# Rounding w2 on GpSimd and reordering the prologue of a transformer block kernel

**Profile.** How to read it: one execution, slowest core, us unless ns; L and a number is a source line. 1 busy time by engine, 2 the same in 40 slices (tenths; PEclk the granted TensorE clock), 3 DMA queues, 4 the chain that set the end, 5 groups by cost and what they waited for, 6 DMA issues and landing times.

```text
span 607.3 us, 12200 instructions
## 1 busy us (share of the span) xinstructions
PE 591.5 (97%) x3898; PEld 527.7 (87%) x3898; DVE 524.2 (86%) x1342; ACT 385.5 (63%) x660; POOL 386.1 (64%) x553
## 2 busy tenths in 40 slices
PE   9999899999999999999999999999999999999995
PEld 7787798989989899998989989898998989897785
DVE  4896988878998889879898789987898898888997
ACT  6647758475776847667684775857477584714661
POOL 1505249185693957659395774939578394898483
PEclk9999999999999999999999999999999999999999
DMA  8400111102102030110302011020200101000002
GB/s 317 146 16 35 36 36 37 35 2 71 35 1 104 0 104 0 69 35 0 104 0 104 0 43 61 0 104 0 88 15 16 56 1 70 1 36 2 36 1 105
DMA packets 8673, 29.09 MB, mean 48 GB/s; under 512 B 1090, under 2 KB 1732, under 8 KB 8388
## 3 DMA queue, kind: packets, MB, share of 16 engines
q1 hardware_dynamic: 8352, 28.45, 13.4%
q10 hardware_dynamic: 292, 0.28, 0.1%
HBM read 20.33 MB, written 8.39 MB: 47 GB/s over the span
## 4 chain that ended last, share of the span: by engine, by line
PE 86%; DVE 8%; ACT 2%; issue 1%; POOL 1%; DMA 1%; POOLq 0%; DVEq 0%
PE F L626 17%; PE M L647 17%; PE M L561 14%; PE T L523 11%; PE T L602 7%; PE F L547 6%; PE T L590 5%; PE state L576 4%; PE T L534 2%; DVE g_lo L1183 2%; PE M L565 1%; DVE st L1102 1%; DVE abs_part L1236 1%; DMA xt_raw<-in_x_turned 1%; DVE y L1160 1%
## 5 line engine op out<-in xcount | busy, mean ns | idle before, releaser
L900 ACT ACTIVATE g<-F,b_all,step 128x512 f32<-128x512 f32 x128 | 99.5, 778 | 51.6 <-PE F L626 51.1
L1183 DVE SCALAR_TENSOR_TENSOR g_lo<-g,vec,g_hi 128x512 fp32r<-128x512 f32 x128 | 114.1, 894 | 19.9 <-ACT g_hi L905 19.0
L647 PE MATMUL M<-w_t,g_hi 128*128 128x256 f32 x496 | 124.8, 289 | 1.2 <-DVE g_lo L1183 0.6
L647 PE MATMUL M<-w_t,g_lo 128*128 128x256 f32 x496 | 121.5, 281 | 0.0
L626 PE MATMUL F<-at_hi,w_t 128*128 128x512 f32 x240 | 100.2, 417 | 0.5 <-ACT g L900 0.5
L647 PEld LDWEIGHTS M<-w_t,g_hi 128*128 128x128 f32 x496 | 93.3, 188 | 3.4 <-DVE g_lo L1183 1.0
L626 PE MATMUL F<-at_lo,w_t 128*128 128x512 f32 x240 | 95.0, 396 | 0.0
L647 PEld LDWEIGHTS M<-w_t,g_lo 128*128 128x128 f32 x496 | 93.6, 189 | 1.2
L444 POOL TENSOR_TENSOR r<-var,minus_half 128x4 f32<-128x4 f32 x16 | 16.7, 1045 | 118.2 <-DVE var L1136 118.2
L905 ACT ACTIVATE g_hi<-g,vec 128x512 fp32r<-128x512 f32 x128 | 89.7, 713 | 0.0
L1102 DVE BATCH_NORM_STATS2 st<-T 128x6 f32<-128x512 f32 x128 | 87.0, 686 | 1.1 <-PE T L523 1.1
(11 more groups left out here) (190 smaller groups left out, 1462.5 us busy)
## 6 DMA issues: line engine op xcount, KB each, us to landing
x_bo<-in_x SPq DMA_DIRECT2D x16, 512.0 KB, 3.3
xt_raw<-in_x_turned SPq DMA_DIRECT2D x15, 512.0 KB, 3.8
out<-y SPq DMA_DIRECT2D x15, 512.0 KB, 2.9
g<-in_w SPq DMA_DIRECT2D x2, 1024.0 KB, 8.8
xt_raw<-in_x_turned SPq DMA_DIRECT2D x2, 256.0 KB, 4.0
attn<-in_wkv SPq DMA_DIRECT2D x1, 512.0 KB, 5.0
y<-in_wq ACTq DMA_DIRECT2D x1, 256.0 KB, 4.0
y<-in_wo SPq DMA_DIRECT2D x1, 256.0 KB, 10.1
```

Of the source, the lines that this page charges most:

```text
L647: mm = pe.matmul(rows[:, 0:E], part[:, h.par, j, t * P:t * P + P], w2_t[:, j], start=(j == 0 and part is g_hi), stop=(j == HC - 1 and part ...
L900: act.activation(g[:, j], F[bank][:], ACT.Gelu, scale=step[:, 0:1], bias=b1_all[:, j:j + 1]).then_inc(gelu_made, 1)
L1183: dve.scalar_tensor_tensor(g_lo[:, h.par, j], g[:, j], vcol("g2", j), f32(g_hi[:, h.par, j]), ALU.mult, ALU.subtract).then_inc(g_lo_made, 1)
```

**Starting point.**

| | before |
|---|---|
| time, median of 3 (range) | 608.68 us (608.46 to 608.71) |
| profiled execution: time, span | 609.05 us, 607.3 us |
| busy: TensorE, VectorE, ScalarE, GpSimd | 591.5, 524.2, 385.5, 386.1 us |
| TensorE busy in 20 to 31.4 us | 9.54 of 11.40 us |
| TensorE busy in 31.4 to 52.5 us | 20.93 of 21.10 us |
| TensorE busy in 52.5 to 66 us | 12.00 of 13.50 us |
| TensorE busy in 66 to 100 us | 33.54 of 34.00 us |
| TensorE busy in each 80 us from 100 to 500 us | 79.94 to 80.00 us |
| mean granted TensorE clock, share of full | 0.998 |

**Reference program.**

```python
q = elu(x @ Wq.T + bq) + 1;  k = elu(x @ Wk.T + bk) + 1;  v = x @ Wv.T + bv      # 16 heads of 16
KV = einsum('bhsd,bhsm->bhmd', k, v)
Z = 1 / (einsum('bhsd,bhd->bhs', q, k.sum(2)) + 1e-6)
attn = einsum('bhsd,bhmd,bhs->bshm', q, KV, Z)
x = layernorm(x + attn @ Wo.T + bo)
def ternary_quant(w):                       # w1 is 1024 x 256, w2 is 256 x 1024
    scale = 1 / clip(mean(abs(w)), 1e-5)
    return clip(round(w * scale), -1, 1) / scale
h = gelu(layer_norm(x) @ ternary_quant(w1).T + b1)
x = layernorm(x + layer_norm(h) @ ternary_quant(w2).T + b2)
```

**Modification.** GpSimd rounds and clips w2 in 8 column blocks each (16 instructions), as soon as `quant` is there, and VectorE keeps only the last step, for which it waits. GpSimd's rows of half 1 are made in half 0. TensorE's abs-sum matmul moves from ahead of half 1's four key/value tiles to behind the second of them, and VectorE's steps from `mean_abs` on move behind key tile 1. The clip and the floor of w1 come later. In half 0, x's low part for half 3 comes ahead of all eight low parts of g instead of behind the third.

```diff
@@ GpSimd, prologue
             rows_plus_bo(Half(0))
-            rows_plus_bo(Half(1))
+            w2_blocks = [w2_raw[:, j * E:(j + 1) * E] for j in range(HC)]
+            pool.wait_ge(prep, PREP_QUANT)
+            for w in w2_blocks:
+                pool.tensor_scalar(w, w, quant[:, 1:2], ROUND, ALU.mult, ALU.add).then_inc(w2_rounded, 1)
+            for j, w in enumerate(w2_blocks):
+                pool.wait_ge(w2_rounded, j + 1)
+                pool.tensor_scalar(w, w, ROUND, 1.0, ALU.subtract, ALU.min).then_inc(w2_clipped, 1)
@@ GpSimd, half
+                if h.n == 0:
+                    rows_plus_bo(h.ahead(1))
                 if h.n < NH - 2:
                     rows_plus_bo(h.ahead(2))
@@ TensorE, prologue
-            pe.wait_ge(prep, PREP_ABS)
-            u, bank = tu.take()
-            pe.matmul(T[bank][:, 0:2], ones[:], abs_sum[:], start=True, stop=True).then_inc(t_filled, 1)
             for t in range(NT):
                 project_kv(t, mu, at_hi, at_lo)
+                if t == 1:
+                    pe.wait_ge(prep, PREP_ABS)
+                    u, bank = tu.take()
+                    pe.matmul(T[bank][:, 0:2], ones[:], abs_sum[:], start=True, stop=True).then_inc(t_filled, 1)
@@ VectorE, prologue
             make_q(Half(1), 1, fu)
+            make_k(Half(1), 0, mu)
+            make_k(Half(1), 1, mu)
             u, bank = tu.take()
...
             done(dve.reciprocal(step[:], quant[:]))
             round_w(0, w1_raw)
-            make_k(Half(1), 0, mu)
-            clip_w(w1_raw)
-            make_k(Half(1), 1, mu)
+            make_k(Half(1), 2, mu)
             dve.wait_ge(xt_loaded[0], 32)
             x_lo(Half(2), xt_hi, xt_lo)
-            make_k(Half(1), 2, mu)
             make_k(Half(1), 3, mu)
-            floor_w(w1_raw, w1_t[:].rearrange("p c h -> p (c h)"))
+            clip_w(w1_raw)
             dve.wait_ge(rows_loaded, 48)
             make_kv(Half(1))
+            floor_w(w1_raw, w1_t[:].rearrange("p c h -> p (c h)"))
...
             weight_lo(2, wo_raw, wo_hi[:], wo_lo[:])
-            round_w(1, w2_raw)
@@ VectorE, half
                 if i == 0:
+                    dve.wait_ge(w2_clipped, HC)
                     floor_w(w2_raw, w2_t[:].rearrange("p j e -> p (j e)"))
...
                 make_attn(h, tu, 0)
-                if h.n == 0:
-                    clip_w(w2_raw)
...
+                if h.n == 0:
+                    x_lo(h.ahead(3), xt_hi, xt_lo)
                 for j in range(HC):
...
-                    if j == 2 and h.n < NH - 3:
+                    if j == 2 and 1 <= h.n < NH - 3:
                         x_lo(h.ahead(3), xt_hi, xt_lo)
```

More of the change, by code:

```diff
@@ L255, in block_kernel @@
         consts_made = sem("consts_made")
+        w2_rounded = sem("w2_rounded")
+        w2_clipped = sem("w2_clipped")
         first_xt_loaded = sem("first_xt_loaded")
@@ L1274, in _ @@
             done(dve.reciprocal(quant[:], mean_abs[:]))
+            assert steps[0] == PREP_QUANT
             settled()
@@ L1512 @@
 PREP_ABS = 14
+PREP_QUANT = 15
 PREP_TERN1 = 21
-PREP_END = 26
-PREP_TERN2 = 28
-PREP_PICK = 30
+PREP_END = 24
+PREP_TERN2 = 26
+PREP_PICK = 28
 ROUND = 1.5 * 2 ** 23
```

**Effect.** The edit hardly moved the run time (-0.28%).

| | before | after |
|---|---|---|
| time, median (range), 8 runs each | 608.75 us (608.44 to 609.24) | 607.22 us (606.82 to 607.93) |
| ratio, 95% interval | | 0.9972 (0.9963 to 0.9982) |
| profiled execution's span | 607.3 us | 605.5 us |
| TensorE busy, 20 to 31.4 us | 9.54 of 11.40 us | 10.69 of 11.40 us |
| TensorE busy, 31.4 to 52.5 us | 20.93 of 21.10 us | 20.16 of 21.10 us |

The kernel is faster by 1.53 us, 0.28%, a little over half of the 2.8 us forecast. The three stretches say where to look: TensorE is better filled in the first and the third, and has a new hole in the second.

What follows compares the result with a forecast made beforehand. TensorE's matmuls bound the kernel from about 66 to 500 us; savings before that move the rest forward. 1.24 + 1.41 + 0.1 + 0.2 - 0.2, about 2.75 us, gave 605.9 us, 8 times in 10 within 604.9 to 607.1.

Steps and rivals of the forecast that it cites:

- x's low part leaves VectorE's full stretch: Half 0: x's low part, 1.76 us, moves into VectorE's 2.62 us wait for g_hi, removing TensorE's 1.41 us wait for a bank.
- The abs-sum matmul no longer stops TensorE: Prologue: two of half 1's key tiles run while TensorE waited 1.24 us for VectorE's sums; the 1.24 us counted as gained.
- the 0.2 us for VectorE's order: Prologue: w1's rounding before key tile 2 and x's low part before key tile 3 may hold the last state sum 0.2 us.
- GpSimd is done with w2 by 38 us, ahead of VectorE's floor: Prologue: sixteen GpSimd instructions from about 25.7 us take 9 to 12 us, ahead of the floor, itself about 1.3 us earlier.
- VectorE loses 2.5 us of w2's work: VectorE sheds w2's rounding and clip, 1.28 and 1.22 us; TensorE hardly waits there, so this alone brings about 0.1 us.
- A part of the 0.42 us at half 1's attention tiles: Behind the 1.41 us wait: moving x's low part perhaps also removes part of TensorE's 0.42 us there, summed as 0.2 us.
- The strongest way to the other side: GpSimd pieces take 1.2 us or more, w2 clipped at 45 us, TensorE's turns wait 3.5 us, about 610 us; slower: 0.04.

**Why the prediction was right in direction and 1.3 us too low.**

The forecast was 605.9 us in a range of 604.9 to 607.1 us. The median came at 607.22 us, just past the upper end as it stands, while the measured ratio on the 608.68 us of the first three runs gives 606.98 us. The direction and the first places of the gains were right. One step failed and took a gain back, and a small term had the wrong sign.

- **x's low part leaves VectorE's full stretch: 1.41 us.** Right, and the main cause of the measured gain. It was said that the low part of x for half 3, in VectorE's idle stretch ahead of the low parts of g, takes away TensorE's wait of 1.41 us for the fourth turn of g. The wait is gone in the changed kernel, and the interval up to that turn is shorter by 1.56 us, of which 1.22 us are left at half 1's first product with Wo. With this move alone the kernel took 607.54 us against 608.74 us, 1.20 of the 1.53 us. With everything but this move it took 608.42 us, ratio 0.9995 (0.9985 to 1.0005), no gain that the times can tell from none.
- **The abs-sum matmul no longer stops TensorE: 1.24 us less 0.2 us.** Right in its mechanism up to 29 us, and nothing of it was left at z. The last state sum of half 1 came 1.53 us earlier, 0.5 us more than the 1.04 us summed, and the 0.2 us for VectorE's order showed (TensorE's wait there was 0.61 us after and 0.40 us before). But all 1.53 us were lost again at z: TensorE waited 0.78 us for z and then went through its turns in 1.65 instead of 1.04 us. In the kernels with the new order 0.2 to 0.4 us are won much later, in the changed kernel between 470 and 535 us; the forecast had no term for them, and their cause is open.
- **GpSimd is done with w2 by 38 us, ahead of VectorE's floor.** This is the step that failed, by the size of one term. GpSimd does w2 in sixteen instructions on 128x256 elements (pieces), eight that round and eight that clip. A piece was priced at 0.55 to 0.75 us, from a 128x256 tensor_scalar of GpSimd elsewhere in the kernel, 9 to 12 us for sixteen. That row has a median of 0.554 us and a maximum of 0.999 us; no row shows 0.75 us as a bound, and at the maximum sixteen would have ended at 41.7 us, behind the floor that the forecast put at 41.2 us. They took 16.7 us, 0.99 us for a rounding piece and 1.10 us for a clip piece, from 25.60 to 42.30 us. VectorE, which reached the floor of w2 at about 40.8 us, waited 1.51 us for it, and y1 and z behind it with it. With the clip pieces left out, so that GpSimd was done at 33.3 us, the floor started at 40.53 us, TensorE's wait for z was gone, and the kernel took 605.93 us, 1.29 us less than the changed kernel. That is the number that shows the cause of the miss. That it meets the forecast of 605.9 us within 0.1 us is in part luck: up to z's turns it won 1.52 us where 1.04 us were summed, and TensorE's wait at the attention tiles grew by 0.33 us where 0.2 us were counted as won.
- **Why the price was wrong.** The row it came from (0.547 us at best) multiplies and adds. So does the rounding, and repeated at the end of the run beside an idle VectorE it took 0.46 us. In the prologue four of the eight took 1.44 to 1.52 us, each beside a long instruction of VectorE (1.21 to 1.42 us) and ending 0.34 to 0.35 us after it; the other four took 0.48 to 0.61 us. One slow piece ran while ScalarE was idle and a fast one while TensorE worked, so it is VectorE that holds them up. The clip subtracts and takes a minimum, and that pair took 1.04 us a piece beside an idle VectorE too: of six pairs tried there only (mult, add) took 0.41 to 0.48 us, the others 1.07 to 1.14 us. A row of the same shape but of other operations was no price for it. It took both causes to be late. By an estimate from these numbers, roundings of 0.46 us with the clips as measured would have ended at about 38.1 us (25.6 + 3.65 + 8.8), and clips of 0.46 us with the roundings as measured at about 37.2 us, both ahead of 40.8 us.
- **VectorE loses 2.5 us of w2's work: about 0.1 us.** It brought nothing that shows: most of the time freed on VectorE went into waits, 1.51 us of it for w2. Yet it is what the prologue's gain hangs on: with the rounding and the clip back on VectorE and the rest of the change kept, the kernel took 607.42 us, z was not waited for, but TensorE waited 0.19 and 0.55 us for the attention tiles on the way to it. Late on GpSimd or on VectorE, w2 costs the same (607.22 and 607.42 us, no difference beyond the intervals).
- **A part of the 0.42 us at half 1's attention tiles: 0.2 us.** Wrong, and of the other sign. The wait stayed at 0.42 us, and 0.3 us more were lost right behind it, ahead of the turns of these tiles. With x's low part alone the wait itself grew to 0.74 us.
- **The strongest way to the other side.** It named the right mechanism (w2 clipped late, VectorE's floor, y1, z and the turns behind it) from 1.2 us a piece on, with w2 clipped at 45 us and a time of 610 us. At 1.04 us a piece, the mean of all sixteen, it came to 42.3 us, and only took back what the prologue had won. The weight given to it was too small, because the price per piece was.

The Trainium skill, "SBUF — State Buffer", section "SBUF: two separate sides", says that VectorE and GpSimd share a pair of ports that one instruction holds to its end, against VectorE instructions with two SBUF inputs or in a two-port mode. The pieces are in line with it. x's low part and the low part of Wo have two SBUF inputs, and the pieces beside them took 1.49 us (rounding) and 1.57 us (clip). The other seven clip pieces ran beside VectorE's shorter work, much of it reading PSUM, and took 1.06 us, as beside an idle VectorE. The three steps on w1 have one input, and beside them the roundings took 1.44 to 1.52 us; that VectorE ran these in a two-port mode no run here shows, nor the ports themselves.

**What to carry to other kernels.**

Work moved from one engine to another is priced on the engine that takes it, by rows with the same two operations and beside the same neighbours, and its end is set against the moment at which the first engine comes back for it. A gain on the path holds only up to the next meeting point: here the key tiles won 1.53 us and the next operand that hung on GpSimd's w2 took them back. When a reorder seems worth nothing, shorten the late operand in one experiment (here by leaving its clip out) before giving the reorder up.

**What the runs showed of the hardware.**

- GpSimd's tensor_scalar on 128x256 f32 took 0.48 us for (mult by a per-partition scalar, add), 0.41 us with two constants, and 1.07 to 1.14 us for (subtract, min), (add, min), (subtract, add), (mult, min) and (subtract, mult), VectorE idle in all. No run here says why.
- VectorE did the clip on all 128x2048 elements in 1.22 us and the rounding in 1.28 us, against 8.30 us for GpSimd's eight clip pieces and 3.65 us for its eight rounding pieces: factors of 6.8 and 2.9. The Trainium skill, "GPSIMD Engine Reference", section "Engine selection", calls GpSimd about 2x slower than VectorE for two inputs and roughly line-rate for one. The traces of this case differ, and the measurement decides.
- In the prologue the eight rounding pieces took 2.2 times as long as beside an idle VectorE (7.92 and 3.65 us). Only the four beside a VectorE instruction of 1.21 to 1.42 us were long, 1.44 to 1.52 us, and each ended 0.34 to 0.35 us after that instruction. The eight clip pieces took 1.06 times as long (8.80 and 8.30 us), all of the difference in the one piece beside the low part of Wo, 1.57 us.
